# Banded attention on one core: output projection, value copies and rotations take other places in three engines' queues

## The diff under test

Three queues of `window_stage` are reordered. No instruction is added or removed, and every wait stays with its instruction.

- PE: out_project(n-2) goes ahead of turn_prob(n-1); both stay ahead of scores(n).
- ACT: v_copy(n+1) goes ahead of prob_copy(n-1), and o_high(n-1) ahead of exp(n).
- DVE: after mask_max(n) come add_y(n-2), o_low(n-1), rotate(n+5, 0), inverse(n), prob_norm(n), rotate(n+5, 1). The second half of a unit is rotated at the end of the step in which PE makes it, not after mask_max of the next.

```diff
             for n in range(N + 1):
                 if n + 1 < N:
                     project_v(n + 1)
+                if n >= 2:
+                    out_project(n - 2)
                 if n:
                     turn_prob(n - 1)
-                if n >= 2:
-                    out_project(n - 2)
                 if n < N:
                     scores(n)
...
                 g, m = n // STEPS, n % STEPS
+                if n + 1 < N:
+                    v_copy(n + 1)
                 if n:
                     prob_copy(n - 1)
-                if n + 1 < N:
-                    v_copy(n + 1)
+                    o_high(n - 1)
                 if n < N:
                     exp(n)
-                if n:
-                    o_high(n - 1)
...
                 if n < N:
                     mask_max(n)
-                if n and n - 1 + AHEAD < N:
-                    rotate(n - 1 + AHEAD, 1)
                 if n >= 2:
                     add_y(n - 2)
+                if n:
+                    o_low(n - 1)
+                if n + AHEAD < N:
+                    rotate(n + AHEAD, 0)
                 if n < N:
                     inverse(n)
                     prob_norm(n)
                 if n + AHEAD < N:
-                    rotate(n + AHEAD, 0)
-                if n:
-                    o_low(n - 1)
+                    rotate(n + AHEAD, 1)
```

## The program it belongs to

```
q, k, v = split(layernorm(x) @ w_qkv.T)         # 16 heads of 128
q, k = rope(q, k)                               # q*cos + rotate_half(q)*sin
scores = q @ k.T / sqrt(128), where i-64 < j <= i, else -inf
y = (softmax(scores) @ v) @ w_o.T               # summed over the 16 heads
x = x + y
```

## The kernel as it stood

| | |
|---|---|
| median of 3 runs | 1926.35 us (1923.78 to 1926.44) |
| profiled execution | 1929.67 us, its span 1927.8 us |
| PE busy | 1741.1 us, 90% of the span |
| PE weight loads | 1460.0 us, 76% |
| DVE busy | 1344.5 us, 70% |
| ACT busy | 800.2 us, 42% |
| POOL busy | 825.8 us, 43% |
| mean granted clock of PE | 0.959 |

### Its profile

One profiled execution on the slowest core, in us unless ns is written; L12 is line 12 of the kernel. 1 busy time (PEld: TensorE's weight loads), 2 busy tenths in 40 slices (PEclk: granted clock), 3 DMA queues, 4 the chain that ended last, 5 costly groups with the idle time before them and its releaser, 6 DMA issues. The chain is left out here.

```text
span 1927.8 us, 40746 instructions
## 1 busy us (share of the span) xinstructions
PE 1741.1 (90%) x15160; PEld 1460.0 (76%) x15161; DVE 1344.5 (70%) x2649; ACT 800.2 (42%) x1961; POOL 825.8 (43%) x1082
## 2 busy tenths in 40 slices
PE   5999999999999999998389999999999967959994
PEld 3888888888888888887267777777777755848883
DVE  5777777777877778888766666666667746825554
ACT  3443444344444444343244554554554443214332
POOL 3333433334333444453363443443344524737772
PEclk9999999999999999999599999999999987979997
DMA  2100000000590000000020010010000015377656
GB/s 97 50 0 0 0 29 22 0 0 1 220 203 0 0 1 1 0 0 0 14 102 2 2 45 2 1 45 2 2 2 2 2 41 212 111 213 210 205 170 250
DMA packets 72008, 108.92 MB, mean 57 GB/s; under 512 B 24096, under 2 KB 52640, under 8 KB 70976
## 3 DMA queue, kind: packets, MB, share of 16 engines
q1 hardware_dynamic: 61552, 77.59, 14.0%
q0 software_dynamic: 9168, 25.31, 3.5%
q10 hardware_dynamic: 1152, 4.19, 0.5%
HBM read 62.37 MB, written 44.96 MB: 56 GB/s over the span
## 5 line engine op out<-in xcount | busy, mean ns | idle before, releaser
L846 POOL TENSOR_TENSOR a_ms<-a_ms,a_esq 128x4 f32<-128x4 f32 x64 | 14.3, 224 | 439.6 <-DVE a_ms L733 439.6
L1424 DVE SCALAR_TENSOR_TENSOR b_sc<-b_ps_s,window_mask 128x512 f32<-128x512 f32 x64 | 44.2, 691 | 166.9 <-PE b_ps_s L1224 166.9
L1340 ACT ACTIVATE b_prob<-b_sc,b_nmax 128x128 f32<-128x128 f32 x256 | 99.8, 391 | 136.3 <-DVE b_nmax L1429 136.3
L1808 POOL DMA_INDIRECT ys<-rows_yb,dest x127 | 121.8, 959 | 66.5 <-ACT rows_yb L2105 36.7
L1198 PE MATMUL b_ps_u<-xh,b_w_hi 128*128 128x512 f32 x256 | 114.1, 446 | 8.0 <-DVE b_rope L1416 3.0
L602 DVE RECIPROCAL a_rz<-a_ps_sz 128x256 f32<-128x256 f32 x64 | 112.4, 1756 | 3.6 <-PE a_ps_sz L350 3.6
L561 ACT ACTIVATE a_sq<-a_ps_og 128x512 f32<-128x512 f32 x64 | 38.3, 598 | 176.7 <-PE a_ps_og L456 161.3
L1512 POOL TENSOR_TENSOR b_Q<-b_rope 128x512 f32<-128x512 f32 x32 | 41.4, 1294 | 163.5 <-DVE b_rope L1416 163.5
L707 DVE TENSOR_TENSOR a_mix_m<-a_ps_av,square_consts 128x512 f32<-128x512 f32 x64 | 44.3, 692 | 87.9 <-PE a_ps_av L436 87.9
L1198 PE MATMUL b_ps_u<-xl,b_w_hi 128*128 128x512 f32 x256 | 101.4, 396 | 0.0
L1198 PE MATMUL b_ps_u<-xh,b_w_lo 128*128 128x512 f32 x256 | 100.7, 393 | 0.0
(11 more groups left out here) (350 smaller groups left out, 6083.3 us busy)
## 6 DMA issues: line engine op xcount, KB each, us to landing
xs<-a_zeros SPq DMA_DIRECT2D x32, 528.0 KB, 14.3
xn_all<-xs SPq DMA_DIRECT2D x32, 528.0 KB
wgu_all<-wgu SPq DMA_DIRECT2D x4, 2048.0 KB, 14.2
b_w_raw<-Wb SPq DMA_DIRECT2D x12, 512.0 KB, 5.6
wgu_all<-ys SPq DMA_DIRECT2D x8, 512.0 KB, 12.1
wgu_all<-ys ACTq DMA_DIRECT2D x8, 512.0 KB, 12.4
X<-x SPq DMA_DIRECT2D x2, 1024.0 KB, 7.3
a_w_raw<-Wv SPq DMA_DIRECT2D x4, 512.0 KB, 6.2
```

The source lines that it names most:

```text
L1340: last = nc.scalar.activation(prob[:, n % 2, h, :], sc[:, h % 2, h // 2, :], ACT.Exp, bias=nmax[:, at:at + 1], accum_out=den[:, n % 2, 0, ...
L1808: pool.indirect_dma_start(ys, bass.IndirectOffsetOnAxis(ap=dest[:, i % HOMES, j:j + 1], axis=0), yb[:, i % YR, j // 2, j % 2, :], None).th ...
```

## Measured

The kernel now needs 2.7% less time.

The changed kernel takes 1873.93 us (median of 4, 1870.56 to 1874.64), the kernel before 1926.39 (median of 4). The ratio is 0.9727, with a 95% interval of 0.9710 to 0.9744, so 52 us less, or 49 to 56 by the interval. Two later comparisons gave 0.9712 (0.9696 to 0.9728) and 0.9720 (0.9706 to 0.9734). The forecast was 1873. DVE's lines have numbers one lower than before: `o_low` is L1442, `prob_norm` L1436.

The account below looks back on a forecast made before the run. PE was taken to bound the kernel, held up each full tile by waits for o_lo and the second half's rotation. Savings of 45 (full tiles), 1 (head) and 7 (tail) make 53: 1926.35 - 53 = 1873 us, range 1862 to 1890.

Parts of the forecast that it names:

- The likeliest case: Full tiles: PE runs through at about 8.41 us a tile, total 1864 to 1887 us; chance 0.70.
- The term for the full tiles: 54 full tiles: the period falls from 9.243 to 8.41 us, saving 45 us.
- The first term: Output projection on PE, moved ahead of the turn: no wait for o_lo, both together 2.00 us where they cost 2.45.
- the rival with the small hand-over: Turn to scores on PE: turn costs 0.44 in place of 0.57, full tiles save 52 us, total 1866; chance 0.10.
- the analogy: Turn to scores: drains like projection to scores, only about 0.09 above a pitch, so the turn would cost 0.44.
- Head: First tiles: the rotations' wait goes, the wait for x_low stays; 1 us gained, between a loss of 1 and 2.5.
- Tail: Tiles without units: projection runs during the exponentials, 6.35 us a tile; 7 us gained, 5.5 if clock falls, 8 at most.
- The new wait on ACT: Value copies ahead of the turn's copy make mix wait; at 8.71 us a tile, 1889 us; chance 0.12.
- The slower rival: DVE's multiply waits behind the first rotation, so the turn comes late; at 3 us late, 1962 us; chance 0.05.

Follow-up runs that it names:

- act_old: The changed kernel with ACT's queue as before (turn's copy ahead of value copies, exponentials ahead of o_high): 1892.57 us, 0.9820 of the kernel before.

## Looking back

### Why the prediction was right

**Cause and terms.** The likeliest case came about. The term for the full tiles was 45 us and measured 52.7. The first term, turn and projection, was put at 2.00 a tile and is 1.94; a unit at 2.90 and is 2.85; the values at 1.39 and are 1.36; scores and mix at 2.12 and are 2.12. So the mis-sized part is small and spread over four groups of PE, which run 0.02 to 0.05 us shorter than the rows that I took for them. That the body's 52.7 us is the 52 of the rival with the small hand-over is chance: the hand-over gave 0.04 of the 0.14 us a tile. The row for turn to scores is a first tile, with 0.57; in the body it is 0.53. The small hand-over (0.44) did not come: the row was nearer (0.57, against 0.53 measured) than the analogy, and the Trainium skill, "TensorEngine Tiling (Array Packing)", Key Properties, on the drain at a change of mode, gives no size of its own.

**Head.** Predicted 1 us gained, measured 0.4 lost (38.12 against 37.71). Two things were missed. In step 1 the value copies delay the turn's copy, since no projection lies between: mix waits 0.8 us. And POOL's combination now runs beside `normalise`, which makes `x_low` late for the projection of the next step (it waits 1.5 us, before 0.6). The kernel before, then the changed one:

```profile
997.51 0.72 DVE L1399 TENSOR_SCALAR b_xn<-X,b_meanvar,b_rstd 128x256 f32<-128x256 f32 x2
```

```profile
996.29 1.27 POOL L1511 TENSOR_TENSOR b_K<-b_rope 128x512 f32<-128x512 f32 x1
...
996.49 2.50 DVE L1398 TENSOR_SCALAR b_xn<-X,b_meanvar,b_rstd 128x256 f32<-128x256 f32 x2
```

**Tail.** Predicted 7 us, measured 6.5 in the first trace and 3.7 in the two others (all against 52.64). The tile of the tail was put at 6.35 and is 6.29, bound as said: `o_low` behind the statistics, the projection behind `o_low`, both in the tail of the changed kernel:

```profile
1497.28 0.66 DVE L1442 TENSOR_TENSOR b_oT_lo<-b_ps_m,b_oT_hi 128x512 fp32r<-128x512 f32 x1
```

```profile
1498.04 0.36 PE L1260 MATMUL b_ps_y<-b_wo_hi,b_oT_hi 128*128 128x256 f32 x1 [0.50 <-issue]
```

What varies is the clock, for which I had allowed 1.5 us (7, or 5.5 if it falls as before): 0.94 in one trace and 0.89 in another of the same kernel are 2.9 us apart. In the first trace it fell as before (0.94 in both), and 6.5 us were gained where I had put 5.5.

**The sum.** 52.7 - 0.4 + 6.5 = 58.8 us between the two first traces, and 56 with the tail of the others. The medians gave 52.5, 57.0 and 54.9. The forecast of 53 lies within that; its terms were 45, 1 and 7 against 52.7, -0.4 and 3.7 to 6.5. The mechanism was right, but that 1873 was met to 1 us is luck: the body gave 7.7 us more than its term, head and tail 2 to 5 less, and the rest of the difference to the medians is scatter outside the stage (5.9 us between the two traces of the kernel before) and of the clock.

**The covers.** The new wait on ACT did not come in the body, and its margin was as computed (0.4 against 0.44). The slower rival, the multiply late behind the first rotation, was not near: with the multiply at 0.69 it ends at 1206.0 in the tile shown, 1.8 ahead of the turn. What the prediction did not say is which edits carry the gain. PE's alone is a loss of 34 us, and ACT's, which looks like an adjustment, is worth 16 to 19 us at the two ends and nothing in between: there DVE's queue is on the path (in the head by `x_low`, in the tail because PE has no units), and `o_low` ahead of the rotations needs `o_high` early. No run has DVE's part without PE's, so what PE's order adds once `o_low` is early is not measured.

### What to carry to other kernels

When a wait is named "issue", set the end of each producer beside the start of the waiting instruction: here the low part ended 0.09 us before it. Moving a consumer up while its producer kept its place cost 34 us here; move the producer in its own queue with it, and whatever the producer itself waits for too. Test each queue's part alone, over head, body and tail separately. Once the body's PE is gapless, look at the ends: four tiles at either end gave another 10 us, some 4 of them by the clock.

### What the runs showed of the hardware

- PE without a gap ran at one period: 446.40 us for 54 tiles in eight traces of five orders of ACT's and DVE's queues. In the kernel before, the values took 1.36 to 1.39 us from tile to tile, in these 1.36 throughout; why an order with waits runs its other groups slower too is left open.
- DVE and POOL get in each other's way for some forms only. The multiply with two inputs in SBUF took 1.18 us beside POOL's additions and 0.69 alone (in the kernel before 0.81 to 1.42 in 60 steps beside them, 0.69 in the four without); POOL's listed time fell from 202.96 to 179.34 us over the body, and its second addition from 1.74 us in the tile of the earlier trace rows to 1.26. Two `normalise` (one tensor, scalars beside it) went from 0.72 to 2.50 us when the change put them beside POOL. The rotations, which read PSUM, took 0.68 in both. The Trainium skill, "SBUF — State Buffer", "Who interferes with whom", says that a DVE instruction with two SBUF inputs contends with a GpSimd instruction that reads SBUF, over a port pair that the two share, and that one with at most one SBUF input does not, unless it is in a two-port mode. The multiply agrees with the first part (1.18 against 0.69), the rotations with the second (0.68 in both). Whether `normalise` runs in a two-port mode no row shows.
- A short idle of PE costs twice. In act_old's head, where it waited 4.7, 2.4 and 2.4 us ahead of projections, the granted clock fell to 1.2 GHz, the lower of its two levels, for part of the stretch (0.89 over the head), and the first of these projections took 2.73 us in place of 1.53. In the changed kernel's head, with no wait over 1.5 us, it stayed at 1.00; in its tail, with waits of 2.1 us, it fell (0.94 to 0.88).
